# Three of the four blocks of a symmetric score matrix multiplied, and the fourth turned, in a four-layer graph network

### What is the reference?

```python
h = jnp.maximum(_layernorm(x, axis=-1), 0.0)
# relational layer
def _edge_scores(h, a_k):
    e = jnp.einsum('bid,bjd->bij', h * a_k[:, 0], h)
    return jax.nn.leaky_relu(e, negative_slope=LEAKY_SLOPE)
e_0 = _edge_scores(h, a_0)
...
scores = jnp.where(adj == 1, e_0, NEG_INF)
scores = jnp.where(adj == 2, e_1, scores)
scores = jnp.where(adj == 3, e_2, scores)
scores = jnp.where(adj == 4, e_3, scores)
alpha = jax.nn.softmax(scores, axis=-1)
x = x + jnp.einsum('bij,bjd->bid', alpha, h)
```

### What does the change do?

- For the second row block, each relation's matmul computes the second 128 columns alone. The bank then holds three blocks of 128x128: (0,0), (0,1) and (1,1).
- The copy by relation reads block (0,1) a second time in place of block (1,0). As this block is the other way round, the adjacency's block (1,0) is turned on TensorE first (`adj_turned`) and written back by VectorE (`relations_back`), after the edges and both penalties have read it. The second penalty so has a ring of three buffers and is made earlier.
- After the fourth copy TensorE turns block (1,0) of `u_rel` back (`rel_back`), and the leaky ReLU becomes three ScalarE instructions, the last one reading the turned block from PSUM.
- The lists of all five engines are in a new order with new places for the cut between turns, and the shared banks are dealt out anew. The lags go up to 9 (the last store), and the loop begins one turn earlier (the load of the adjacency).

Of the lists only TensorE's new one for the middle is shown.

```diff
-FIRST, LAST = 0, 8
+FIRST, LAST = -1, 9
 
 
 R_X0, R_ADJ, R_X0B, R_H0B, R_PEN0, R_STACK, R_V = 2, 8, 6, 4, 4, 3, 3
 R_PT = 12
-R_R1, R_X1B, R_R2, R_X, R_VALS, R_Y, R_YREL, R_U, R_PR, R_PRT, R_PEN, R_HID = 2, 2, 2, 2, 2, 1, 2, 1, 1, 1, 1, 1
+R_R1, R_X1B, R_R2, R_X, R_VALS, R_Y, R_YREL, R_U, R_PR, R_PRT, R_PEN, R_HID = 2, 2, 2, 2, 2, 1, 2, 1, 1, 1, 3, 1
...
+        PEN_RING = {1: 1, 3: R_PEN}
...
-        pen = {1: sb("pen1", [P, R_PEN, T, N], BF16), 3: sb("pen3", [P, R_PEN, T, N], BF16)}
+        pen = {1: sb("pen1", [P, 1, T, N], BF16), 3: sb("pen3", [P, R_PEN, T, N], BF16)}
...
+                  "rel_back": (leaky_done, 1)}
...
+        def twice(b):
+
+            t = b[:, 0:P]
+            return bass.AP(t.tensor, t.offset, [list(t.ap[0]), [P, 2], [P, 2], [1, P]])
...
+                act.wait_ge(filled["rel_back"], g.done())
                 if g.has(1):
                     act.wait_ge(pr_done["rel"], g.past(1, 2))
-                act.activation(e_t["rel"][:], u_t["rel"][:, g.place(R_U)], ACT.Prelu, alpha=SLOPE).then_inc(leaky_done, 1)
+                u, e = u_t["rel"][:, g.place(R_U)], e_t["rel"]
+                act.activation(e[:, 0], u[:, 0], ACT.Prelu, alpha=SLOPE)
+                act.activation(e[:, 1, P:N], u[:, 1, P:N], ACT.Prelu, alpha=SLOPE)
+                act.activation(e[:, 1, 0:P], bank("rel_back")[:, 0:P], ACT.Prelu, alpha=SLOPE).then_inc(leaky_done, 1)
...
+            def relations_back(g):
+
+                if g is None:
+                    return
+                dve.wait_ge(filled["adj_turned"], g.done())
+                dve.wait_ge(edges_done, g.done())
+                dve.wait_ge(pen_ready[1], g.done())
+                dve.wait_ge(pen_ready[3], g.done())
+                dve.tensor_copy(adj_b[:, g.place(R_ADJ), 1, 0:P], bank("adj_turned")[:, :].bitcast(BF16)[:, 0:P])\
+                    .then_inc(emptied["adj_turned"], 1)
...
+                dve.wait_ge(emptied["adj_turned"], g.done())
...
-                                    bank(use)[:, :].rearrange("p (t n) -> p t n", t=T)).then_inc(rel_picked, 1)
+                dve.copy_predicated(u_t["rel"][:, g.place(R_U)].rearrange("p t (c n) -> p t c n", c=T),
+                                    rel_is[:, r].rearrange("p t (c n) -> p t c n", c=T),
+                                    twice(bank(use))).then_inc(rel_picked, 1)
...
+            def adj_turned(g):
+
+                if g is None:
+                    return
+                bank_free("adj_turned", g)
+                pe.wait_ge(adj_kept, g.done())
+                pe.transpose(bank("adj_turned")[:, :].bitcast(BF16)[:, 0:P], adj_b[:, g.place(R_ADJ), 1, 0:P], identb[:])\
+                    .then_inc(filled["adj_turned"], 1)
+
+            def rel_back(g):
+
+                if g is None:
+                    return
+                bank_free("rel_back", g)
+                pe.wait_ge(rel_picked, g.done(RELS))
+                turn(bank("rel_back")[:, 0:P], u_t["rel"][:, g.place(R_U), 1, 0:P]).then_inc(filled["rel_back"], 1)
+
             def rel_scores(g, r):
+
                 if g is None:
                     return
                 use = f"rel_scores{r}"
                 bank_free(use, g)
                 pe.wait_ge(hTa_done, g.part(RELS, r + 1))
-                for t in range(T):
-                    ins = pe.matmul(bank(use)[:, t * N:(t + 1) * N], hTa[:, r, t * P:(t + 1) * P],
-                                    hT_t["rel"][:, g.place(2)], start=True, stop=True)
-                ins.then_inc(rel_filled, 1)
+                h = hT_t["rel"][:, g.place(2)]
+                pe.matmul(bank(use)[:, 0:N], hTa[:, r, 0:P], h, start=True, stop=True)
+                pe.matmul(bank(use)[:, N:N + P], hTa[:, r, P:N], h[:, P:N], start=True, stop=True).then_inc(rel_filled, 1)
...
+            def iteration(at):
+                rel_scores(at(7), 0)
+                gat_logits(3, at(8))
+                rel_scores(at(7), 1)
+                turned_chunk(at(4), 4)
+                rel_scores(at(7), 2)
+                gat_values(1, at(6))
+                scores_chunk(at(3), 5)
                 rel_scores(at(7), 3)
                 turn_rows("tail_turned", "ln1", at(5))
                 scores_chunk(at(3), 6)
+                gat_logits(1, at(6))
                 turned_chunk(at(4), 5)
+                scores_chunk(at(3), 7)
                 probs("gat3", at(8))
+                rel_back(at(7))
                 hidden(at(5), 1)
...
+                layer_out("gat3", at(8))
                 hidden(at(5), 0)
...
+                adj_turned(at(6))
                 turned_chunk(at(4), 6)
                 probs("gat1", at(6))
                 ffn_out(at(5))
...
                 neg_max(at(3))
                 layer_out("gat1", at(6))
+                probs("rel", at(7))
+                turn_rows("front_turned", "front", at(1))
+                turned_chunk(at(4), 7)
+                scores_chunk(at(2), 0)
                 layer_out("rel", at(7))
                 weigh_values(at(4))
...
                 adj_both(at(1))
...
                 turned_chunk(at(3), 0)
+                turn_rows("rel_turned", "rel", at(6))
+                turned_chunk(at(3), 1)
                 scores_chunk(at(2), 1)
...
                 o_turned(at(4))
...
+                late_weights(at(2))
                 qk(at(1))
                 scores_chunk(at(2), 2)
+                turned_chunk(at(3), 2)
+                turn_rows("ctx_turned", "ctx", at(4))
+                turn_rows("gat3_turned", "gat3", at(7))
+                scores_chunk(at(2), 3)
+                turned_chunk(at(3), 3)
+                attn_out(at(4))
+                gat_values(3, at(7))
                 v_rows(at(1))
...
                 scores_chunk(at(2), 4)
...
                 turn_rows("gat1_turned", "gat1", at(5))
...
...
```

More of the change, by code:

```diff
@@ L389, in iteration, with ending @@
                 restack(at(1))
+                stack_max(at(2))
+                load_adj(at(-1))
+            def ending(at):
+                store_parts(at(1))
+                restack(at(1))
+                store(at(9))
+                stack_max(at(2))
+            def iteration(at):
+                load_x(at(0))
+                store(at(9))
+                load_adj(at(-1))
+                store_parts(at(1))
+                restack(at(1))
+                stack_max(at(2))
             sp.dma_start(x0[:, 0], x_d[0]).then_inc(x_loaded[0], 16)
@@ L563, in beginning, with ending, iteration @@
                 scales("ln1", at(4))
+                x1_gain(at(4))
+                keep_adj(at(0))
                 scales("front", at(0))
-                x1_gain(at(4))
+            def ending(at):
+                x1_offset(at(5))
                 x_offset(at(1))
[L567 to L571, removed]
                 scales("ln2", at(5))
                 scales("rel", at(6))
-                scales("gat3", at(7))
                 y2_gain(at(5))
                 tail_end(at(5))
+                scales("gat3", at(7))
+                scales("gat1", at(5))
                 clear_pick(at(6))
-                x_offset(at(1))
+                scales("ln1", at(4))
+                part2(at(1))
+                part3(at(1))
+                x4_end(at(8))
+                h_offset(at(1))
+                x1_gain(at(4))
+            def iteration(at):
+                x1_offset(at(5))
+                scales("ln2", at(5))
+                scales("rel", at(6))
+                y2_gain(at(5))
+                tail_end(at(5))
+                scales("gat3", at(7))
+                x4_end(at(8))
                 scales("gat1", at(5))
+                clear_pick(at(6))
                 part2(at(1))
@@ L825, in beginning, with ending @@
             def beginning(at):
-                normalise("front", at(1))
+                values0(at(2))
+                exps(at(4), 3)
+                normalise("ln1", at(5))
+                tail_turned(at(5))
+                exps(at(4), 4)
+                exps(at(4), 5)
+                hidden(at(5), 0)
+                hidden(at(5), 1)
+                normalise("front", at(1))
+                exps(at(4), 6)
+                turned("front", at(1))
+                exps(at(4), 7)
+                normalise("ln2", at(5))
+                copy_o(at(4))
+                part1(at(1))
+                ctx_turned(at(4))
+                exps(at(3), 0)
+                exps(at(3), 1)
+                normalise("gat1", at(5))
+                exps(at(3), 2)
+            def ending(at):
+                values0(at(2))
+                turned("gat1", at(6))
+                scaled_heads(at(7), 2)
+                gat_logits("gat3", at(8))
+                scaled_heads(at(7), 3)
+                normalise("ln1", at(5))
+                gat_values("gat1", at(6))
+                probs("gat3", at(8))
+                tail_turned(at(5))
+                gat_logits("gat1", at(6))
+                exps(at(4), 3)
+                probs_turned("gat3", at(8))
```

(197 more changed lines are left out.)

343 lines of the change are left out of this document (70 added, 273 removed), and 3 rows, old and new, of the table USES.

### What did one profiled run look like?

How to read it: one execution, slowest core, us unless ns; L and a number is a source line. 1 busy time by engine, 2 the same in 40 slices (tenths; PEclk the granted TensorE clock), 3 DMA queues, 4 the chain that set the end, 5 groups by cost and what they waited for, 6 DMA issues and landing times.

```text
span 872.6 us, 23524 instructions
## 1 busy us (share of the span) xinstructions
PE 806.2 (92%) x6360; PEld 663.2 (76%) x6360; DVE 716.4 (82%) x3093; ACT 728.8 (84%) x1793; POOL 500.4 (57%) x1129
## 2 busy tenths in 40 slices
PE   3688999999999999999999999999999999998663
PEld 2356788888888888888888888888888888776442
DVE  3676899999999999999999999999999998866541
ACT  1256799999999999999999999999999999888642
POOL 2336566666666766666666667666666665444320
PEclk9689999999999999999999999999999999999875
DMA  3542222222232222322222222232222222000000
GB/s 89 135 118 76 80 65 75 62 74 75 79 77 71 81 77 57 80 72 62 75 75 80 73 76 80 65 77 69 75 63 74 75 68 62 8 8 7 8 6 12
DMA packets 91921, 57.63 MB, mean 66 GB/s; under 512 B 10896, under 2 KB 87696, under 8 KB 91792
## 3 DMA queue, kind: packets, MB, share of 16 engines
q1 hardware_dynamic: 90016, 55.29, 23.4%
q10 hardware_dynamic: 1776, 0.85, 0.4%
HBM read 39.07 MB, written 16.78 MB: 64 GB/s over the span
## 4 chain that ended last, share of the span: by engine, by line
PE 84%; issue 5%; DVE 3%; ACT 3%; POOL 2%; DMA 2%; SPq 1%; POOLq 0%; DVEq 0%; ACTq 0%
PE small L1577 13%; PE small L1345 13%; PE small L1603 10%; PE small L1539 6%; PE o_ps L1494 6%; PE small L1527 6%; PE st_ps L1479 6%; PE s_ps L1449 6%; PE st_ps L1477 6%; PE small L1553 4%; PE small L1426 3%; PE small L1436 2%; PE small L1516 2%; DMA bqkv_c<-in_L_gnn_bqkv_dram 1%; PE small L1414 1%
## 5 line engine op out<-in xcount | busy, mean ns | idle before, releaser
L1055 DVE CUSTOM_DVE_ANT_0 masked<-s_ps,pen 128x256 bf16<-128x256 f32 x512 | 189.5, 413 | 5.5 <-PE s_ps L1449 5.4
L701 ACT ACTIVATE pT<-st_ps 128x512 f32<-128x512 f32 x256 | 153.4, 601 | 5.1 <-PE st_ps L1479 4.9
L1577 PE MATMUL small<-hT_rel,hTa 128*128 128x256 f32 x512 | 132.6, 393 | 0.0
L1160 DVE COPY_PREDICATED u_rel<-rel_is,small 128x512 f32<-128x512 uint16 x128 | 93.5, 730 | 21.0 <-PE small L1577 20.0
L1577 PEld LDWEIGHTS small<-hT_rel,hTa 128*128 128x128 f32 x512 | 91.8, 195 | 11.9 <-ACT vals_gat L754 0.3
L1479 PE MATMUL st_ps<-qs,ks 98*128 98x256 bf16 x512 | 98.5, 273 | 0.0
L1449 PE MATMUL s_ps<-ks,qs 96*128 96x256 bf16 x512 | 94.4, 276 | 4.3 <-DMA ks<-scratch_dram 2.4
L1477 PE MATMUL st_ps<-pen,identb 128*128 128x512 bf16 x256 | 97.7, 381 | 0.1
L432 POOL TENSOR_SCALAR vareps_ln<-moments_ln 128x2 f32<-128x2 f32 x64 | 12.3, 191 | 123.6 <-DVE moments_ln L1011 123.6
L1479 PEld LDWEIGHTS st_ps<-qs,ks 98*128 98x128 bf16 x512 | 50.5, 99 | 34.7 <-issue 0.6
L1603 PE MATMUL small<-vals_gat,prT_gat 128*128 128x129 f32 x512 | 70.5, 281 | 2.4 <-ACT prT_gat L809 1.6
(11 more groups left out here) (158 smaller groups left out, 2271.1 us busy)
## 6 DMA issues: line engine op xcount, KB each, us to landing
scratch_dram<-parts SPq DMA_DIRECT2D x32, 384.0 KB, 2.4
qs<-scratch_dram SPq DMA_DIRECT2D x192, 64.0 KB, 2.9
ks<-scratch_dram SPq DMA_DIRECT2D x192, 64.0 KB, 2.9
adj_i<-in_adj_dram SPq DMA_DIRECT2D x32, 256.0 KB, 2.9
x<-in_x_dram SPq DMA_DIRECT2D x32, 128.0 KB, 2.3
out_dram<-x SPq DMA_DIRECT2D x32, 128.0 KB, 1.9
hid<-in_L_gnn_W_dram ACTq DMA_DIRECT2D x2, 256.0 KB, 6.4
qs<-mT SPq DMA_DIRECT2D x32, 8.0 KB
```

The costliest lines, as they stand in the source:

```text
L701: act.activation(pT[:, n % R_PT], st_ps[:, s % 2], ACT.Exp, scale=QK_SCALE).then_inc(exp_done, 1)
L1055: ins = dve.tensor_tensor_reduce(masked[:, t, i], s_ps[:, t, i], pen0[:, g.place(R_PEN0), t], -1.0, -LOWEST, ALU.add, ALU.min, mx[:, g.pla ...
L1577: ins = pe.matmul(bank(use)[:, t * N:(t + 1) * N], hTa[:, r, t * P:(t + 1) * P], hT_t["rel"][:, g.place(2)], start=True, stop=True)
```

### How fast was the old version?

| | us |
|---|---|
| median of 3 runs | 877.67 (875.73 to 878.81) |
| the profiled execution | 874.36 |
| its span | 872.6 |
| TensorE busy | 806.2 (92%) |
| VectorE busy | 716.4 (82%) |
| ScalarE busy | 728.8 (84%) |
| GpSimd busy | 500.4 (57%) |

### Faster or slower?

Run time went up by 1.1%.

The changed kernel takes 885.56 us (median of 5 runs, 884.76 to 887.43), the kernel before 875.73 us on the same chip: a ratio of 1.0107, 95% interval 1.0081 to 1.0132. The profiled execution has a span of 883.9 us against 872.6.

The account below looks back on a forecast made before the run. TensorE was taken to set the pace: 35.0 us saved less turns of 4.9 and 4.5 leaves 25.6 net, of which about two thirds, 17 us, counts. So 877.7 - 17 = 861 us, range 850 to 873.

Parts of the forecast that it names:

- the new lists were taken as neutral: Lists of all engines: new orders cost nothing in the 861 us forecast, and stood only as a risk of ending near 890.
- two thirds of the work saved on TensorE: Whole kernel: of TensorE's net saving of 25.6 us about two thirds counts, 17 us, as ScalarE's pace leaves little slack.
- The saving on TensorE: Relational score matmuls: 256 records shrink from 0.259 us to 0.122 us each, 35.0 us saved before the added turns.
- The turns: TensorE, per graph: an added float32 turn of 0.152 us and a bf16 turn of 0.141, 4.9 and 4.5 us over 32 graphs.
- TensorE sets the pace: Middle of the run, 350 to 600 us: TensorE busy 249.98 of 250 us, about 23.85 us per graph, ScalarE and VectorE behind.
- ScalarE's leaky step: ScalarE, per graph: one instruction of 0.644 us becomes three of about 1.04 us, bringing ScalarE to 22.7 us.
- the copy back: VectorE, per graph: an added copy below 0.27 us, with VectorE staying near 22.0 us.
- The way to slower: New orders leave TensorE 5% idle, 1.2 us per graph against 0.8 saved, ending near 890 us; chance of slower 0.12.

### Why was the prediction wrong?

**The step that failed: the new lists were taken as neutral.** The prediction said that the time falls by two thirds of the work saved on TensorE, 17 us, with new orders in every engine's list as no more than a risk. The lists are the main cause of the measured outcome: with the same turned half in the old lists, those of the kernel before, the kernel took 874.0 us (ratio 0.9976), with the new lists 885.56 (ratio 1.0107), and with all four blocks multiplied and nothing turned the new lists alone took 906.55 against 877.02. (The new lists come with their own dealing of the three shared PSUM banks, which was not tried apart, but with these banks kept one move in VectorE's list took the loss back; the turns in the old lists went through a fourth bank that is idle then.) By a walk back through the trace from each piece to what released it, they close a loop over four engines of 24.30 us per graph: from the hidden copies on ScalarE over TensorE's feed-forward output and turned relational probabilities, ScalarE's copy of these, TensorE's relational output, and VectorE's residual and what follows it in its list, back to a norm on ScalarE. Nothing in the prediction looked at what stood between a piece and the piece that it releases on another engine, only at sums per engine.

**What shows the loop.** Moving three VectorE pieces (a penalty and two relations, as the comparisons of the adjacency with a relation's number are called here) from behind the relational residual into the 0.61 us per graph for which VectorE waits ahead of it brought the changed kernel to 875.01 us (ratio 0.9969), as fast as the old lists with the turned half (0.9976), and the walk back no longer passes VectorE. Filling a wait of the same 0.61 us on ScalarE with a piece that does not lie on the loop left it at 886.43. Changing the order of the pieces inside the loop left it at 887.89. Moving the relational probabilities ahead, on ScalarE and TensorE, cut VectorE's wait before the residual too, from 8.6 to 2.1 us in 14 graphs, but made TensorE wait for a PSUM bank, and took 888.63 us: another loop had closed. So the length of a wait did not tell what it was worth: filling one paid where the work moved lay on the loop and no other loop closed. The three pieces gained 1.4%, some 12 us; what part of it is the filled wait, and what part that one relation per graph no longer took 0.82 us but 0.28, is open. The shorter relations are not enough in themselves: with the probabilities moved ahead they were as short, at 888.63 us.

**The saving on TensorE was mis-sized, and so was what of it counts.** For the relational matmuls the prediction divided a line's busy time by its records: 0.259 us for 256 columns, 0.122 for 128, 35.0 us saved. Of records that follow one another without a wait the starts lie 0.216 us apart for 256 columns and 0.111 for 128, so 256 records save 27 us, and about 22 after the two turns, by the spacing of single turns (0.109 and 0.055 us). The busy time of these matmuls together fell from 132.6 to 110.9 us, 21.7 in place of the 35.0. And in the old lists the halved columns alone brought 8.7 us, a third of their 27, not two thirds: the rest came back as waits, TensorE's idle time by spacing going from 0.65 to 1.24 us per graph. The turns, priced at 9.4 us of TensorE, cost 5.7 us there, so the whole turned half brings 3 us in the old lists (ratio 0.9976, interval 0.9955 to 0.9998). In the new lists the columns brought 22.0 us, more than in the old. By the walk back the halved matmuls lie outside the way in the old lists and hold under 1% of it in the new ones, so in either the saving counted only until a way without them was the longest; with the new lists and all four blocks they had held 14%. That is a reading of the traces, and no run tests it apart.

**"TensorE sets the pace" was read from a number that could not say it.** TensorE was busy 249.98 of 250 us before, and the prediction took this as a full engine. For the kernel before that was nearly so, but the number would have read the same otherwise: with the three pieces moved TensorE is busy 250.00 of 250 us and idle, by the spacing of starts, for 1.14 us per graph. The records' times include some 0.17 us from a matmul's start to its end beyond the spacing, so waits shorter than that vanish: by spacing, TensorE's own work per graph was 23.4 of 24.02 us before and is 22.6 of 24.30 after. Its idle time rose from 0.65 to 1.66 us per graph, while the busy share only fell from 99.99 to 99.4%. The share of weight loads shows it better, 211.85 of 250 us before, 204.32 after, and 201.24 with the new lists and all four blocks. The Trainium skill, in Perfetto Trace Analysis under Identifying the Most-Contended Engine, says that the busy share of matmuls is not a good measure of how close TensorE is to its limit, as matmuls are pipelined, and names the share of the peak rate and the share of weight loads instead; on the weight loads these traces agree, with the numbers just given.

**What was right.** ScalarE's leaky step came out at 36.7 us for 32 graphs, 1.15 us each where 1.04 was estimated, the copy back at 0.225 us. The way to slower that the prediction named, TensorE idle 1.2 us per graph under the new orders and an end near 890, is what happened: 1.0 us more idle time per graph, 885.56 us. It had been given a chance of 0.12.

### What carries over to other kernels?

In a pipeline of fixed lists with several engines over 90% loaded, a change that also makes the lists anew is two changes: price them apart, and expect the lists to weigh as much as the work saved. Before filling the longest wait, follow the waits round until they close: what paid here was work that left that loop, from behind a piece on it into the wait ahead of the piece. Then follow them again, as a new order can close another loop. The busy share of pipelined matmuls hides waits shorter than a matmul's own latency, so take the spacing of starts.

### What did the runs show of the hardware?

One of the four relations of a graph (VectorE's comparison of the adjacency with a relation's number, 128x512 from and to SBUF) took 0.82 us in place of 0.28 in 12 of 14 graphs of the changed kernel. Each of these began 0.10 us after a GpSimd `tensor_tensor` on 128-partition tiles in SBUF (`y2g`) had begun, and ended some 0.15 us after `y2g` had. The relation before it began 0.10 us ahead of `y2g` and took 0.28 us; `y2g` took 0.78 us there and 0.73 in the kernel before. The small `mneg` took 0.66 us in place of 0.17 in 13 of 14 graphs, begun 0.10 us after GpSimd's `x1b`. With the pieces moved forward no relation took over 0.30 us, while `mneg` stayed long. In the kernel before, a relation overlaps GpSimd's `x1g` in each graph too, but begins 0.26 us ahead of it, and takes 0.28 us. So in these traces the order of the two starts goes with who is held up. The Trainium skill, in SBUF under Who interferes with whom, says that VectorE in a two-port mode contends with GpSimd for a shared pair of ports, which the one that issues first holds for its whole instruction while the other is blocked; the durations here agree with that, but no run isolates the port.
